# Next sequence's convolution, gates and first inverse placed among the experts and attentions of this one

**Profile.** The page is one execution under the profiler, slowest core; times in us unless marked ns, Lnnn a source line. Parts: engine busy times, 40 slices in busy tenths (PEclk is TensorE's granted clock), DMA queues, the critical chain, the costliest instruction groups (busy, mean ns, idle before and its releaser), DMA issues.

```text
span 3905.5 us, 91889 instructions
## 1 busy us (share of the span) xinstructions
PE 2951.9 (76%) x40000; PEld 1578.4 (40%) x40000; DVE 1975.3 (51%) x3543; ACT 1440.1 (37%) x3142; POOL 745.2 (19%) x828
## 2 busy tenths in 40 slices
PE   3777867778687786887868878678786787867877
PEld 2652236522374233741337413464134641346413
DVE  6533675336743458434484354733547435574356
ACT  3332343333443334434244252342423425334253
POOL 1212112121131201212013110221102212022120
PEclk8898888988789887998879988799887998869987
DMA  4111121111211112111121111301113011130111
GB/s 121 26 45 27 28 54 27 45 25 27 55 26 45 26 27 61 20 45 26 26 61 20 45 27 25 68 14 44 27 26 69 14 44 28 25 70 13 53 16 27
DMA packets 218530, 146.12 MB, mean 37 GB/s; under 512 B 160264, under 2 KB 205320, under 8 KB 212752
## 3 DMA queue, kind: packets, MB, share of 16 engines
q1 hardware_dynamic: 197776, 121.36, 13.0%
q10 hardware_dynamic: 20352, 18.88, 3.5%
HBM read 105.50 MB, written 34.66 MB: 36 GB/s over the span
## 4 chain that ended last, share of the span: by engine, by line
PE 52%; DVE 24%; DMA 12%; issue 5%; ACT 2%; SPq 2%; POOL 2%; DVEq 0%; POOLq 0%; ACTq 0%
PE bank L812 6%; PE bank L567 5%; PE bank L869 4%; DVE arenaB L1202 4%; DMA parts_scratch<-arenaB 4%; DMA arenaA<-parts_scratch 3%; PE bank L800 3%; PE bank L586 3%; PE bank L761 3%; PE bank L752 2%; DMA l_scratch<-arenaB 2%; PE bank L582 2%; PE bank L753 2%; PE bank L465 2%; PE bank L849 2%
## 5 line engine op out<-in xcount | busy, mean ns | idle before, releaser
L1445 DVE TENSOR_REDUCE arenaB<-bank 128x2 f32<-128x1024 f32 x256 | 311.9, 1221 | 291.9 <-PE bank L800 291.9
L1068 ACT ACTIVATE arenaB<-bank,arenaB 128x512 f32<-128x512 f32 x512 | 346.7, 683 | 172.9 <-DVE arenaB L1445 166.4
L1264 DVE TENSOR_TENSOR arenaB<-bank,W 128x256 f32<-128x256 f32 x384 | 161.5, 423 | 325.1 <-PE bank L567 319.5
L567 PE MATMUL bank<-arenaB 64*64 64x64 f32 x6144 | 253.4, 237 | 86.3 <-DVE arenaA L1280 52.4
L800 PE MATMUL bank<-arenaB 48*128 48x512 bf16 x512 | 175.8, 428 | 174.8 <-POOL arenaB L1608 174.8
L812 PE MATMUL bank<-arenaB 128*1 128x512 f32 x1024 | 276.0, 633 | 28.8 <-DVE arenaB L1450 28.8
L465 PE MATMUL bank<-W 128*128 128x512 f32 x580 | 288.8, 639 | 0.0
L869 PE MATMUL bank<-arenaB,arenaA 128*128 128x512 f32 x512 | 269.8, 611 | 12.1 <-ACT arenaB L1086 12.1
L586 PE MATMUL bank<-arenaB 64*64 64x64 f32 x6144 | 256.8, 235 | 23.1 <-issue 14.4
L567 PEld LDWEIGHTS bank<-arenaB 64*64 64x64 f32 x6144 | 226.3, 150 | 105.1 <-DVE arenaA L1280 59.0
L1602 POOL TENSOR_TENSOR arenaB<-arenaB,arenaA 128x512 f32<-128x512 f32 x120 | 150.8, 1262 | 591.8 <-DMA arenaA<-comb_scratch 444.4
(11 more groups left out here) (206 smaller groups left out, 5551.6 us busy)
## 6 DMA issues: line engine op xcount, KB each, us to landing
arenaA<-comb_scratch SPq DMA_DIRECT2D x24, 1280.0 KB, 9.1
arenaB<-gamma_scratch SPq DMA_DIRECT2D x16, 1024.0 KB, 9.5
l_scratch<-arenaB SPq DMA_DIRECT2D x32, 512.0 KB, 2.7
arenaA<-eg_scratch SPq DMA_DIRECT2D x16, 768.0 KB, 9.4
arenaA<-parts_scratch SPq DMA_DIRECT2D x96, 128.0 KB, 5.0
arenaA<-parts_scratch ACTq DMA_DIRECT2D x96, 128.0 KB, 5.4
A<-l_scratch SPq DMA_DIRECT2D x512, 4.0 KB, 1.8
arenaB<-x_scratch SPq DMA_DIRECT2D x512, 4.0 KB
```

The lines of the kernel that those rows point to most:

```text
L567: mm = pe.matmul(cell(AB, res_half(e, g), q), L[c][s, q, :], T[s, q, :], start=True, stop=True)
L1068: ex = sc.activation(Ering[i % 8], ps[PAIR_BANK[p % 3] + t][:, :], ACT.Exp, bias=mcol[:, i % 8:i % 8 + 1], scale=-1.0, accum_out=zcol[:, i ...
L1264: ve.tensor_tensor(Wm[:, 4 * g:4 * g + 4, :], group(AB, g).rearrange("a (q t) -> a q t", q=4), mask, ALU.mult).then_inc(w_ev.sem, 1)
L1445: ve.tensor_reduce(mcol[:, 2 * (p % 4):2 * (p % 4) + 2], both(bank), AX, ALU.min).then_inc(a_m.sem, 1)
```

**Timings so far.**

- median of three runs: 3871.13 us
- the profiled execution, its own time: 3907.32 us
- the profiled execution, span: 3905.5 us
- mean granted clock of TensorE: 0.86
- busy: TensorE matmul, weight load: 2951.9 us (76%), 1578.4 us (40%)
- busy: VectorE, ScalarE, GpSimd: 1975.3 us (51%), 1440.1 us (37%), 745.2 us (19%)
- chain that ended last: TensorE 52%, VectorE 24%, DMA 12%, issue 5%
- one sequence, by two equal instructions of the chain (1444.06 and 1929.51): 485.45 us

**Computes.**

```python
x = x + gated_delta_attn(layernorm(x))   # conv of 4 taps, silu, gates, recurrence over tokens
x = x + moe_ffn(layernorm(x))            # 15 experts, top 3, and one shared expert
x = x + attn_1(layernorm(x))             # 16 heads, softmax summed over queries' scores
x = x + nested_attn(layernorm(x))        # 8 heads, nested input and output widths

# gated_delta_attn, cut
mixed = silu(causal_conv(h @ W_qkv.T, conv_w))      # 2048 channels: q 512, k 512, v 1024
beta = sigmoid(h @ W_b.T)
g = -exp(A_log) * softplus(h @ W_a.T + dt_bias)
def step(S, (q, k, v, g, b)):                       # 16 value heads of 64
    S = S * exp(g)
    S = S + k * (v - S @ k) * b
    return S, S @ q
out = rmsnorm(o * silu(h @ W_z.T)) @ W_out.T
```

**Patch.** The next sequence's input norm (into its own tile `xn0`), all 16 `qkv` tiles and their three added taps are issued among the experts of this one: a pair of tiles after every second expert. The convolved tiles go straight into their final places and use two PSUM banks; the experts' `fc1` therefore has two pairs of banks instead of three. The gates are computed at the start of the first attention, their stores to DRAM follow, and the per-token columns come at its end. In the nested attention the four silus (each over four tiles), L of chunks 0 to 3, its diagonal blocks and two substitutions are issued, and the first inverse behind its last matmuls. The broadcasts of the gates' products (`QG`, `glB`) and of the decays of chunks 4 to 7 start when the nested attention's outputs are ready. What is left ahead of the chunk loop is `front` of chunks 0 and 1; `front` of 2 and 3 moves into chunk 1 of the loop, and decays, keys and `front` of 4 and 5 into chunk 0, as those of 6 and 7 were in chunk 2. The substitutions for chunks 4 to 7 move by one chunk. The first sequence does all this in advance, one step after the other; the last one prepares nothing. Tiles get other places in the two arenas.

Core of the diff (TensorE, VectorE, ScalarE, then the DMA queue):

```diff
@@ tensor
+            def qkv_pair(b, t):
+                if t >= 2:
+                    pe.wait_ge(taps.sem, taps.at(b, 3 * t))
+                else:
+                    pe.wait_ge(l0_dve.sem, l0_dve.at(b, 3))
+                for t1 in (t, t + 1):
+                    pe.matmul(conv_bank(t1), w("wqkv", 128 * ORDER[t1], 128 * ORDER[t1] + 128), xn0[:, :],
+                              start=True, stop=True).then_inc(qkv_mm.sem, 1)
...
-                for t in range(4, NT):
-                    qkv(b, t)
...
-                for c in (4, 5):
-                    pe.wait_ge(fr_ok.sem, fr_ok.at(n0 + c - 2, 2))
-                    keys(n0 + c, c, CD if c == 4 else AB)
-                    front(n0 + c, c, CD if c == 4 else AB)
-                pe.wait_ge(taps.sem, taps.at(b, 3 * NT))
-                start_inverse(n0, 0)
-                pe.wait_ge(fr_ok.sem, fr_ok.at(n0 + 5, 2))
-                for k in range(3):
-                    x_level(n0, 0, k)
-                    tz_level(n0, 0, k)
-                pe.wait_ge(conv.sem, conv.at(b, NT))
+                if b > 0:
+                    pe.wait_ge(fin.sem, fin.at(b - 1, 2))
+                pe.wait_ge(conv.sem, conv.at(b, 4))
+                front(n0, 0, AB)
+                pe.wait_ge(w_ev.sem, w_ev.at(n0, 6))
+                front(n0 + 1, 1, CD)
...
                 def fc1(j):
-                    k = j % 3
-                    if j >= 3:
-                        pe.wait_ge(f_act.sem, f_act.at(b, j - 2))
-                        pe.wait_ge(f_dve.sem, f_dve.at(b, j - 2))
+                    k = j % 2
+                    if j >= 2:
+                        pe.wait_ge(f_act.sem, f_act.at(b, j - 1))
+                        pe.wait_ge(f_dve.sem, f_dve.at(b, j - 1))
...
                     fc1(j)
                     if j >= 4:
                         fc2(j - 2)
+                    if follow and j - 2 in IN_FFN[:7]:
+                        qkv_pair(b + 1, 2 * IN_FFN.index(j - 2) + 2)
...
                 pe.wait_ge(a_act.sem, a_act.at(b, 1))
+                if follow:
+                    pe.wait_ge(g_dve.sem, g_dve.at(b + 1, 5))
...
-                keep_warm(10)
+                if follow:
+                    first_keys(b + 1)
+                    pe.wait_ge(l_ok.sem, l_ok.at(b * NC + NC + 3, 1))
                 pe.wait_ge(b_dma.sem, b_dma.at(b, 12 * 16))
...
-                    if i == 11:
-                        pe.wait_ge(x_in_s.sem, x_in_s.at(b + 1, 16))
-                        mean(b + 1, 0)
...
-                for t in range(4):
-                    qkv(b + 1, t)
+                if follow:
+                    start_inverse(n0 + NC, 0)
+                    x_level(n0 + NC, 0, 0)
+                    tz_level(n0 + NC, 0, 0)
+                    x_level(n0 + NC, 0, 1)
                 pe.wait_ge(b_at.sem, b_at.at(b, 2))
...
@@ scalar
-                    if i == 22:
-                        gate_beta(b + 1)
...
+                    if follow and j - 2 in IN_FFN[:7]:
+                        first_taps(b + 1, 2 * IN_FFN.index(j - 2) + 2)
...
                 spread(sc, b, 1, a_dve, a_wr, a_dma, KX[0:48, :, :], 8)
+                if follow:
+                    gates(b + 1)
...
                 spread(sc, b, 1, b_dve, b_wr, b_dma, KH[0:96, :, :], 16)
+                if follow:
+                    conv_silu(b + 1, 0)
+                    conv_silu(b + 1, 1)
+                    conv_silu(b + 1, 2)
+                    conv_silu(b + 1, 3)
@@ vector
+            def first_keys(b):
+                n0 = b * NC
+                ve.wait_ge(eg_in0.sem, eg_in0.at(b, 64))
+                ve.wait_ge(kk_mm.sem, kk_mm.at(n0 + 3, 1))
+                for c in range(4):
+                    decays(n0 + c, c)
+                    keys(n0 + c, c, CD, c)
...
-                for t in range(2, NT, 2):
-                    conv_pair(b, t)
...
+                front(n0, 0, AB)
+                front(n0 + 1, 1, CD)
...
-                    if c == 2:
+                    if c == 0:
+                        ve.wait_ge(eg_in.sem, eg_in.at(b, 32))
+                    if c in (0, 2):
                         decays(n + 4, c + 4)
-                        keys(n + 4, c + 4, CD)
-                        front(n + 4, c + 4, CD)
+                        full(n + 4, c + 4)
                         decays(n + 5, c + 5)
+                    if c == 1:
+                        front(n + 1, 2, CD)
...
                 layer_norm(b, 1)
+                if follow:
+                    first_centre(b + 1)
...
                 for j in range(2, NE):
                     hidden(j)
+                    if follow and j in IN_FFN:
+                        conv_pair(b + 1, 2 * IN_FFN.index(j))
...
                 project(a_mm, a_dve, 3, w("bk"), 6, ks, ksp, scale)
+                if follow:
+                    gates_split(b + 1)
+                    gates_softplus(b + 1)
+                    gates_decay(b + 1)
...
-                layer_norm(b + 1, 0)
+                if follow:
+                    for k in range(2):
+                        substitute(b + 1, k)
                 heads_out(0)
-                gates_split(b + 1)
-                gates_softplus(b + 1)
+                if follow:
+                    level(n0 + NC, 0, CD)
                 heads_out(1)
-                conv_pair(b + 1, 0)
...
@@ sync (the queue of DMAs)
+                if follow:
+                    for k in range(2):
+                        block_inverses(b + 1, k)
+                    sp.wait_ge(b_at.sem, b_at.at(b, 2))
+                    gate_loads(b + 1)
                 sp.wait_ge(fin.sem, fin.at(b, 3))
                 sp.dma_start(out[b, :, :], x[:, :]).then_inc(y_out.sem, 16)
-                if follow:
-                    gate_rows(b + 1)
```

More of the change, by code:

```diff
@@ L43 @@
 NLN = 4
-LN_BANK = (6, 0, 0, 0)
+LN_BANK = 0
+FRONT_AT = (0, 1, 4, 5, 2, 3, 6, 7)
+IN_FFN = (1, 3, 5, 7, 9, 11, 13, 15)
 LN_EPS, RMS_EPS = 1e-5, 1e-6
@@ L164, in build, with conv_out, conv_bank @@
         prod = sb("prod", [128, 2, BASE - 1, BASE - 1])
-        slot[0] = 6
-        ybuf = [take(1) for _ in range(4)]
         slot[0] = 18
[L169 to L173, removed]
+        ta, RT = take(1), take(1)
+        slot[0] = 32
+        tna, tw, tu = (take(1) for _ in range(3))
+        td, tl, EG, EGm, D1 = ta, hsq, ta, tw, tu
+        def conv_out(t):
+            return KT[:, t, :] if t < 4 else QT[:, t - 4, :] if t < 8 else VT[:, t - 8, :]
+        def conv_bank(t):
+            return ps[4 + t % 2]
         slot[0] = 0
@@ L262, in build @@
         lu_ok = Signal("l_unit_diagonal", 2)
-        l_wr, a8_in = Signal("l_stored", 16), Signal("l_blocks_in", 256)
+        l_wr, a8_in = Signal("l_stored", 16), [Signal(f"l_blocks_in{i}", 256) for i in range(2)]
         sub = Signal("substitution", 2 * BASE - 3)
-        x8_wr, z8_in = Signal("inverse8_stored", 16), Signal("z8_in", 256)
+        x8_wr, z8_in = Signal("inverse8_stored", 16), [Signal(f"z8_in{i}", 256) for i in range(2)]
         t8_mm, x_mm, tz_mm = Signal("t8_mm", 2), Signal("level_x_mm", 6), Signal("level_tz_mm", 6)
@@ L360, in gate_rows, with first_decays, gate_loads @@
                 sp.dma_start(gl_d, gl[:, :]).then_inc(gl_st.sem, 16)
+                sp.wait_ge(eg_st.sem, eg_st.at(b, 64))
                 sp.wait_ge(gm_st.sem, gm_st.at(b, 32))
+            def first_decays(b):
+                for k in range(2):
+                    for h in range(2):
+                        sp.dma_start(Dec2[k][rows(h), :],
+                                     eg_d[h, 2 * k:2 * k + 2, :, :].rearrange("c q t -> (c q t)").unsqueeze(0).broadcast_to([64, 2 * S])
+                                     ).then_inc(eg_in0.sem, 16)
+            def gate_loads(b):
                 for e in range(2):
@@ L370, in gate_rows @@
                                  ).then_inc(gl_in.sem, 16)
+                for h in range(2):
+                    sp.dma_start(DecA[rows(h), 4:NC, :, :].rearrange("a c q t -> a (c q t)"),
+                                 eg_d[h, 4:NC, :, :].rearrange("c q t -> (c q t)").unsqueeze(0).broadcast_to([64, 4 * S])
+                                 ).then_inc(eg_in.sem, 16)
             def diagonal_blocks(b, k):
@@ L403, in block_inverses @@
                         sp.dma_start(Z8[to:to + 8, 2 * ring:2 * ring + 2, :, 8 * blk:8 * blk + 8].rearrange("j c q t -> j (c q) t"),
-                                     x8_d[ring, 16 * blk:16 * blk + 16, h, :].rearrange("z (j t) -> j z t", j=8)).then_inc(z8_in.sem, 16)
+                                     x8_d[ring, 16 * blk:16 * blk + 16, h, :].rearrange("z (j t) -> j z t", j=8)).then_inc(z8_in[ring].sem, 16)
             def sequence(b, follow):
-                for k in range(NC // 2):
+                for k in range(2, NC // 2):
                     diagonal_blocks(b, k)
@@ L445, in sequence @@
                                  max_d[16 * g:16 * g + 16, :].rearrange("q t -> (q t)").unsqueeze(0)).then_inc(b_rdma.sem, 16)
```

(267 more changed lines are left out.)

365 lines of the change are left out of this document (147 added, 218 removed).

**Effect.** Change in run time: +2.3%.

| | before | after |
|---|---|---|
| median of the runs taken side by side | 3875.53 us | 3965.94 us (3950.2 to 3985.64) |
| ratio | | 1.0229, 95% interval 1.0174 to 1.0284 |
| the profiled execution, span | 3905.5 us | 3983.8 us |
| mean granted clock of TensorE | 0.86 | 0.84 |
| TensorE matmul, VectorE busy | 2951.9, 1975.3 us | 2805.1, 1970.6 us |

The kernel became 2.3% slower, where 3750 us was forecast.

A forecast was written before the change was run, and what follows sets the result against it. TensorE waits for VectorE in 67.4 us per sequence ahead of the chunk loop. 70 - 47 = 23 us, 161 over seven; first sequence 45 more, last 12 less: gain about 128, 120 trusted, so 3750 us, range 3685 to 3830.

The forecast's parts named there:

- the term for the chunk loop: Chunk loop of 120 us: taking over decays, keys and fronts of chunks 2 to 5 costs 8 us per sequence.
- from the nested attention's norm to the next chunk 0: Stretch up to the chunk loop: nearly all its preparation leaves the path, gaining 70 us per sequence.
- 16 tiles and taps among the experts: Experts: VectorE has room for 48 taps, but TensorE gets 16 more matmuls and pairs wait on single banks; 17 us.
- gates and token columns around the first attention: First attention: gates ahead of its scores, and token columns, cost 8 us per sequence.
- late transfers of products and decays: Ahead of chunk 0: transfers start only when nested attention's outputs are ready, and chunk 0 waits; 14 us per sequence.
- The first sequence's preparation: Start of the run: the first sequence prepares itself without overlap, an estimated 45 us more.
- the end after the last chunk 7: End of the run: the last sequence prepares nothing, some 12 us less.
- The way to the other side: Experts: two-bank lock costs some 45 us per sequence, late transfers another 10; about 3900 us; slower given 0.08.

**Why the prediction was wrong.**

The kernel became 2.3% slower (3965.94 us against 3875.53) although a gain of some 120 us was forecast. The main cause is one move inside the diff that the prediction did not price: the substitutions for chunks 4 to 7 were put one chunk later in VectorE's order. With nothing but these two put back the kernel took 3762.43 us, 203.5 us less; with nothing but these two moved in the kernel before, that one took 182.9 us more. TensorE waited 196.1 us for the blocks that follow them, 16 times some 12 us.

The failed step is the term for the chunk loop. The prediction said that the loop takes over decays, keys and fronts of chunks 2 to 5 for 8 us per sequence, by adding up work; the later substitutions, which the diff moves in the same loop, stood in the sum at nothing. The loop became 34.1 us longer, and 26.6 of them went away when the substitutions were put back. The prediction did not follow the result of the substitution to its reader: after the last instruction on VectorE there are still a store, 16 loads and their landing, 8.6 us, before TensorE can start the next chunk's inverse. At the end of chunk 1 a whole chunk lies between the two and hides this; at the end of chunk 2 nothing does, and VectorE also has the work on chunks 6 and 7 ahead of it. VectorE was busy 63.9 of 179.5 us in the loop of one sequence: it lacked no time, the order was wrong.

In the changed kernel the substitution began right behind the instruction ahead of it on VectorE, with no idle time between them, at 1671.6 us, although the loads of its input had all been issued by 1646.1 us. The Trainium skill, in "PSUM — Partial Sum Buffer" (Engine vs sequencer instructions), calls VectorE's queue strict FIFO. The trace agrees with that. With the substitution one chunk earlier the same store and loads cost TensorE nothing in the loop: none of the 16 waits is left. The Trainium skill, in "DMA: Bandwidth & Descriptors" (Rules for kernel authors), says to issue a DMA early, to compute, and to wait for it late. The trace agrees with that too.

The other terms, as means over the seven sequences that another one follows, in the kernel before and in the changed one with the substitutions put back:

| term, us per sequence | predicted | measured |
|---|---|---|
| from the nested attention's norm to the next chunk 0 | -70 | -61.8 |
| 16 tiles and taps among the experts | +17 | +20.5 |
| gates and token columns around the first attention | +8 | +5.8 |
| work that moved into the loop | +8 | +7.6, with the next row |
| late transfers of products and decays | +14 | in the row above |
| sum | -23 | -28.0 |
| substitutions one chunk later, in the changed kernel | nothing | +26.6 |

The first sequence's preparation cost 38.4 us more in the changed kernel (chunk 0 starts at 164.4 us, not 126.0), where 45 was estimated, and the end after the last chunk 7 took 7.9 us less (297.0 against 304.9), where 12 was.

With the substitutions back the kernel gained 122.6 us (3762.43 us against 3885.04 beside it), close to the 120 that were forecast. That is in part luck, since terms that were 8.2 and 3.5 us per sequence too favourable stand against others that were 2.2 and 14.4 us too dear. The traces flatter the table a little as well: the two profiled executions differ by 160.7 us, the medians by 122.6.

- Why the gain behind the nested attention fell 8 us short of the 70 was not followed.
- The experts were right for a partly wrong reason. It was feared that two banks would lock convolutions and experts together. The trace after shows a pair of experts with its pair of tiles every 6.86 us (the `qkv` matmuls of two tiles begin at 1841.52 and 1848.38), which is six expert matmuls and two `qkv` matmuls at the 0.86 us that the chain shows for each. So TensorE has no gap there, and the stretch pays mostly for added matmuls: 16 times 0.86 us is 13.8 us. The fewer banks may cost something, too: in the last sequence, with no tiles among them, the experts took 61.4 us where they had taken 57.3; how much of that the banks are was not tested.
- The wait for the late transfers was mis-sized: 14 us were booked, yet all of the loop but the substitutions grew by 7.6 us, the work that moved there included. In the changed kernel VectorE's decay for chunk 4 started without idle time before it, although it stands behind a wait for the late broadcast. The 9.5 us "at best" for such a transfer are the row's median, not its least.
- The way to the other side was named wrongly: a lock of banks and late transfers, while it was a wait at chunks 3 and 5. Its time of 3900 us was too low as well.
- The range left out what the diff's order on one engine could do; with the substitutions back, 3762 us lies inside it.

**What to carry to other kernels.**

When work moves between stages, follow every result to its reader, by way of DRAM if it goes there: here a group of instructions of 3 us that feeds 8.6 us of DMAs had to stand one full iteration ahead of its reader, although VectorE was busy for only about a third of the loop. A sum of moved work does not see this; a list that sets, for every producer in the loop, the iteration it stands in against the iteration that reads it would have. A slower result does not condemn the whole change: one line put back turned 2.3% slower into 3.3% faster.

**What the runs showed of the hardware.**

The 16 small loads behind one substitution were issued on one queue about 0.37 us apart (5.75 us in all), so issuing them took longer than the last one's landing (1.54 us) and the store's (1.54 us) together.

The loss per sequence in the loop is larger than its two waits. It lies in two chunks: in the mean of eight sequences chunk 3 took 28.9 us and chunk 5 27.9 in the changed kernel, against 15.5 and 15.1 with the substitutions back, while chunks 0 to 2, 4 and 6 differ by less than 0.7 us each. Of these 26.3 us, 22.9 are idle time ahead of the inverse. Most of the rest is TensorE's clock: after a wait of some 12 us the matmuls from the start of the inverse to the zeros that open the chunk's solve took 5.5 us instead of 3.6, at a mean granted clock of 0.59 instead of 1.00. So TensorE ran them for the most part at the lower of its two levels (1.2 GHz, the full one being 2.4 GHz). One such stretch, first in the changed kernel, then with the substitutions back (columns as in the earlier trace rows, the clock third from the end):

```profile
1683.44:1689.20 5.76, 5.23 (x128) 5.09 (x129) 0.85 (x2) 1.43 (x4) 0.00 (x0) 0.57 0.24 70
1587.57:1591.11 3.54, 3.01 (x131) 2.88 (x130) 1.54 (x4) 2.02 (x5) 0.00 (x0) 1.00 0.30 110
```
